# Relu and maximum of y in one vector instruction, and one inverse root for two norms

## The chip, the cores and the metric

The kernel runs on one core of one Trainium2 chip. The metric is the time of one execution in device microseconds (us); less is better. The engines are TensorE (PE in the rows), the vector engine (DVE), ScalarE (ACT) and GpSimd (POOL); each works through its own queue in order, and they wait for each other through semaphores. SyncE (SP) issues nearly all transfers.

## The reference

A block with 1024 rows of width 256 (32 batches of 32 rows). The first part sums a relu over all pairs of rows of a batch; the second is a feed-forward layer with quantised operands. In the kernel's terms:

```
c      = relu(cond @ W3.T + b3) @ Wc.T + b1
a, b   = v @ Wa.T, v @ Wb.T
s[i]   = sum over j of relu(a[i] + b[j] + c)
y      = relu(s @ W2.T + b2)
xq     = quantise(y * rsqrt(mean(y*y) + 1e-5))     # 127 / max(abs) per row, rounded
h      = gelu(silu(xq @ w1q.T + b1))
n      = (h - mean h) * rsqrt(var h + 1e-5) * g + b
out    = x + quantise(n * rsqrt(mean(n*n) + 1e-5)) @ w2q.T + b2
```

w1q and w2q are the weights rounded to -1, 0 or 1 times their mean size.

## The kernel before, in words

The 1024 rows are 8 tiles of 128 (t = 0 to 7, LAST = 7, TAIL = 4). A tile is 4 batches; its pair sums are 8 units (u = 0 to 7), one for a batch and a half of the width. For a unit TensorE writes 128 x 1024 sums a[i] + b[j] + c to PSUM (zps, line 330); the sum of their magnitudes is made by the vector engine (line 760) or, for units 2 and 5, by ScalarE (zabs, line 621) with GpSimd (half and fold, lines 1049 and 1053). The relu follows from half the sum of the value and its magnitude: sT (line 777) adds the linear part, and TensorE projects it to y (lines 357, 358).

The tiles are pipelined by hand. Each engine has one loop over t and u, and in it stand the steps of other tiles at fixed units: while the pair sums of tile t run, y and its scale belong to tile t-1, the product up to h, tanh (th), silu (hs) and gelu (hg) to t-2, the normalisation of h and of n to t-3, the quantised n, the product down and the result o to t-4. Rows for tile t+2 are projected (lines 290 to 296) and split into three parts for the exact sums. For t = 6 and 7 there are no more rows to project. Behind the loop each engine has a written-out tail for the tiles still under way.

The steps that matter here, per tile:

- y: ScalarE does relu (`relu_y`, line 568) and then the sum of squares (572). The vector engine takes the maximum (`peak_y`, 789). GpSimd makes rr1, the inverse root of the mean square, in two instructions (`inverse_root`, 1018 and 1020). The vector engine makes top1 (795), half1 (800), inv1 (801), c1 (805) and undeq1 (811); ScalarE quantises (578); GpSimd splits undeq1 into parts (1034 to 1040); TensorE transposes (369, 371).
- h: ScalarE makes tanh (594), the vector engine hs (818), ScalarE gelu (601) and the centred sum of squares (611). GpSimd makes rstd (`inverse_root`) and nmurs (`shift`, 1024). ScalarE normalises to hn (627); GpSimd multiplies by the gain (hw, 1062) and adds the offset (n, 1071). In the tail the vector engine does both (960, 969).
- n: ScalarE sums squares (634), the vector engine takes the maximum (823), GpSimd makes rr2 (`inverse_root` again), the vector engine the scales (795 to 805), ScalarE or in the tail the vector engine quantises (640, 830). TensorE transposes (403) and multiplies (411); the vector engine makes o (838) from that and xb, the residual that GpSimd prepares (1079). The two halves of the product up (385, 386) and the product down share PSUM, so the product up waits for o of an earlier tile, and the transposition of line 403 waits for hs.

Small per-row numbers (128 x 1) lie in columns of one tile, `cols`. Between its products TensorE does spare ones (line 315), which nobody reads.

## Time and profile before

| | us |
|---|---|
| median of 3 runs | 177.76 |
| the three runs | 174.58, 177.76, 185.87 |
| the profiled execution | 175.56 |
| its span, first to last instruction | 173.8 |

| engine | busy us | share of the span | instructions |
|---|---|---|---|
| PE | 129.4 | 74% | 1017 |
| DVE | 128.3 | 74% | 210 |
| ACT | 113.2 | 65% | 186 |
| POOL | 101.1 | 58% | 149 |

All the rows below are of the one profiled execution. A timeline row gives the start in us from the span's start, the duration, the engine, the line, the operation, what it writes and reads, the shapes, and in brackets how long the engine stood idle ahead of it and which work released it.

### The profile page before, as it was taken

The numbers are of one execution on the slowest core, as the hardware profiler recorded it, in microseconds if no ns is written. First come the engines' busy times: TensorE is split into PE (matmuls) and PEld (weight loads), VectorE is DVE, ScalarE is ACT, GpSimd is POOL, SyncE is SP. The second block draws the span as 40 slices with busy tenths as digits, with TensorE's granted clock in tenths as the row PEclk, the third lists the DMA queues.
The fourth block names the chain that finished last, engine by engine and source line by source line (L and its number), as shares of the span: only waits on it lengthen the run. The fifth ranks groups of instructions, "written<-read, shape, count | busy, mean of one in ns | idle before, by whom it ended". The sixth has DMA issues, their size and how long they took to land.

```text
span 173.8 us, 2992 instructions
## 1 busy us (share of the span) xinstructions
PE 129.4 (74%) x1017; PEld 88.4 (51%) x1024; DVE 128.3 (74%) x210; ACT 113.2 (65%) x186; POOL 101.1 (58%) x149
## 2 busy tenths in 40 slices
PE   1398825895989799699799989988599577490283
PEld 0265513673757476357566957754475353130162
DVE  0011656999798777829979997987888998779842
ACT  0331443644671959847897997998778796679651
POOL 0000000482653356697799889989989989692410
PEclk9999685899999999879999999999789999855569
DMA  5980389594364265059037405903921001012001
GB/s 132 258 253 0 91 132 331 156 252 159 91 115 100 75 123 111 0 153 179 6 91 141 104 7 150 149 0 91 185 92 62 0 0 60 6 30 60 0 30 60
DMA packets 22530, 17.53 MB, mean 101 GB/s; under 512 B 1154, under 2 KB 21963, under 8 KB 22516
## 3 DMA queue, kind: packets, MB, share of 16 engines
q1 hardware_dynamic: 22036, 17.13, 40.8%
q10 hardware_dynamic: 480, 0.22, 0.5%
q8 instruction: 8, 0.13, 0.3%
q14 instruction: 6, 0.05, 0.1%
HBM read 13.15 MB, written 4.19 MB: 100 GB/s over the span
## 4 chain that ended last, share of the span: by engine, by line
PE 29%; DVE 21%; ACT 16%; issue 14%; POOL 10%; DMA 8%; SPq 1%; DVEq 0%; POOLq 0%; ACTq 0%
DVE sabs L760 7%; PE zps L330 7%; DVE hs L818 3%; DMA stat<-scratch 3%; DMA w1raw<-in_L_cond_W_dram 3%; ACT hg L601 3%; POOL hw L1062 3%; PE abps L357 3%; ACT squares_n L634 2%; PE hps L315 2%; PE zps L411 2%; PE abps L290 2%; PE hps L385 2%; DVE t L866 2%; DMA scratch<-parts 2%
## 5 line engine op out<-in xcount | busy, mean ns | idle before, releaser
L760 DVE TENSOR_REDUCE sabs<-zps 128x32 f32<-128x1024 f32 x48 | 58.2, 1218 | 13.3 <-PE zps L330 13.3
L330 PE MATMUL zps<-c,stat 96*128 96x256 bf16 x256 | 40.9, 284 | 9.0 <-DMA stat<-scratch 5.4
L1049 POOL TENSOR_TENSOR half<-zabs 128x512 f32<-128x512 f32 x16 | 21.9, 1371 | 29.0 <-ACT zabs L621 28.3
L330 PEld LDWEIGHTS zps<-c,stat 96*128 96x128 bf16 x256 | 25.1, 101 | 15.2 <-issue 5.5
L621 ACT ACTIVATE zabs<-zps 128x1024 f32<-128x1024 f32 x16 | 16.3, 1017 | 11.6 <-PE zps L330 11.6
L315 PE MATMUL hps<-c,ident 128*128 128x256 bf16 x78 | 15.9, 287 | 0.0
L1020 POOL TENSOR_TENSOR cols<-cols,c 128x1 f32<-128x1 f32 x24 | 13.3, 555 | 2.0
L1071 POOL TENSOR_TENSOR n<-hw,lnbbc 128x1024 f32<-128x1024 f32 x6 | 14.1, 2349 | 0.2 <-issue 0.2
L1062 POOL TENSOR_TENSOR hw<-hn,lngbc 128x1024 f32<-128x1024 f32 x6 | 14.1, 2351 | 0.0
L1053 POOL TENSOR_TENSOR fold<-half 128x256 f32<-128x256 f32 x16 | 12.8, 801 | 1.3
L1018 POOL TENSOR_SCALAR cols<-cols 128x1 f32<-128x1 f32 x24 | 5.5, 231 | 11.1 <-ACT squares_h L611 3.8
L1012 POOL TENSOR_TENSOR parts<-rest,parts 128x512 bf16<-128x512 f32 x6 | 7.0, 1160 | 8.5 <-ACT parts L562 8.5
L594 ACT ACTIVATE th<-hps,cols 128x1024 f32<-128x1024 f32 x8 | 8.9, 1112 | 4.3 <-PE hps L386 4.1
L601 ACT ACTIVATE hg<-hs,cols 128x1024 f32<-128x1024 f32 x8 | 9.2, 1145 | 3.9 <-DVE hs L818 3.8
L290 PE MATMUL abps<-w1T,xT 128*128 128x256 f32 x32 | 10.3, 453 | 1.5 <-ACT xT L550 1.5
L823 DVE TENSOR_REDUCE cols<-n 128x1 f32<-128x1024 f32 x8 | 9.6, 1206 | 1.3 <-POOL n L1071 1.3
L784 DVE TENSOR_TENSOR rest<-abps,parts 128x512 f32<-128x512 f32 x8 | 5.5, 685 | 6.7 <-ACT parts L558 6.7
L385 PE MATMUL hps<-t1T,q1T 128*128 128x512 bf16 x25 | 9.1, 425 | 1.8 <-DVE o L838 0.8
L558 ACT ACTIVATE parts<-abps 128x512 bf16<-128x512 f32 x8 | 4.7, 587 | 8.7 <-PE abps L296 8.7
L357 PE MATMUL abps<-w2T,sT 128*128 128x256 f32 x32 | 9.3, 414 | 0.6 <-DVE sT L777 0.6
L818 DVE SCALAR_TENSOR_TENSOR hs<-th,hps 128x1024 f32<-128x1024 f32 x8 | 9.7, 1211 | 0.1
L634 ACT ACTIVATE squares_n<-n 128x1024 bf16<-128x1024 f32 x8 | 8.3, 1043 | 1.7 <-DVE n L969 1.7
(124 smaller groups left out, 283.2 us busy)
## 6 DMA issues: line engine op xcount, KB each, us to landing
stat<-scratch SPq DMA_DIRECT2D x16, 384.0 KB, 5.5
scratch<-parts SPq DMA_DIRECT2D x8, 384.0 KB, 2.7
xrow<-in_x_dram SPq DMA_DIRECT2D x8, 128.0 KB, 5.6
f1raw<-in_L_ffn_w_dram SPq DMA_DIRECT2D x1, 1024.0 KB, 7.2
f2raw<-in_L_ffn_w_dram SPq DMA_DIRECT2D x1, 1024.0 KB, 7.5
xres<-in_x_dram SPq DMA_DIRECT2D x8, 128.0 KB, 3.6
out_dram<-o SPq DMA_DIRECT2D x8, 128.0 KB, 1.7
lngbc<-in_L_ffn_ln_g_dram SPq DMA_DIRECT2D x1, 512.0 KB, 6.6
```

What stands on the lines that cost most here:

```text
L290: nc.tensor.matmul(abps[:, 1, :], xT[:, t % 2, c, :], w1T[:, VC + c, :], start=(c == 0), stop=(c == VC - 1))
L315: nc.tensor.matmul(spare, ident16[:, :], c16[:, 0:V], start=True, stop=True)
L330: last = nc.tensor.matmul(zv[:, ih * HB:(ih + 1) * HB, jh * HB:(jh + 1) * HB], stat[:, t % DEEP, b, ih, jh, vh * P:(vh + 1) * P], pairsel, ...
L357: nc.tensor.matmul(abps[:, 0, :], sT[:, t % 2, vh, :], w2T[:, vh, :], start=(vh == 0), stop=False)
L601: nc.scalar.activation(hg[:, t % 2, :], hs[:, :], ACT.Gelu, scale=col("half1", t), accum_out=col("hsum", t))\
L621: nc.scalar.activation(zabs[:, m % 2, :], zps[:, k % 2, :], ACT.Abs).then_inc(sm["zabs_sb"], 1)
L760: nc.vector.tensor_reduce(sabs[:, t % 2, vh, b * S:(b + 1) * S], zps[:, k % 2, :].rearrange("p (i j) -> p i j", j=S), axis=AX, op=ALU.add, ...
L818: nc.vector.scalar_tensor_tensor(hs[:, :], th[:, :], 1.0, hps[:, :, :].rearrange("p a c -> p (a c)"), ALU.add, ALU.mult)\
L1020: nc.gpsimd.tensor_tensor(col(out_name, t), col(var_name, t), neghalf, ALU.pow).then_inc(done, 1)
L1049: nc.gpsimd.tensor_tensor(half[:, :, :], src[:, :, 0:S // 2], src[:, :, S // 2:S], ALU.add).then_inc(sm["half_sb"], 1)
L1062: nc.gpsimd.tensor_tensor(hw[:, :], hn[:, t % 2, :], lngbc[:, :], ALU.mult).then_inc(sm["hw_sb"], 1)
L1071: nc.gpsimd.tensor_tensor(n[:, t % 2, :], hw[:, :], lnbbc[:, :], ALU.add).then_inc(sm["n_sb"], 1)
```

## The change

The vector engine now does relu of y out of PSUM and keeps the row maximum in the same instruction (`relu_y` takes the place of `peak_y`, at the same point of its queue); ScalarE keeps only the sum of squares, scaled to a mean. y gets a 257th column that holds sqrt(256 x 1e-5), so that its square adds epsilon, and the root of y needs one instruction on GpSimd. The sums for the variance of h (tile t) and for the mean square of n (tile t-1) lie side by side (`joint`), and one pair of instructions (`roots`) makes both roots. undeq1 is made from inv1 by a product and no longer from half1 by a reciprocal. On ScalarE the squares of n stand ahead of the quantisation of y.

```diff
-        yr = sb("yr", [P, 2, V])
+        yr = sb("yr", [P, 2, V + 1])
...
+        joint = sb("joint", [P, 4, 3, 2])
+        JOINT = {"hsq": (0, 0), "nsq": (0, 1), "hvar": (1, 0), "nvar": (1, 1), "rstd": (2, 0), "rr2": (2, 1)}
...
-            def relu_y(t):
-                act.wait_ge(sm["y_ps"], t + 1)
-                if t >= 2:
-                    act.wait_ge(sm["q1_sb"], t - 1)
-                nc.scalar.activation(yr[:, t % 2, :], abps[:, 0, :], ACT.Relu).then_inc(sm["yr_sb"], 1)
+            def square_y(t):
                 act.wait_ge(sm["yr_sb"], t + 1)
...
-                nc.scalar.activation(squares_y[:, :], yr[:, t % 2, :], ACT.Square, accum_out=col("ysq", t)).then_inc(sm["ysq_sb"], 1)
+                nc.scalar.activation(squares_y[:, :], yr[:, t % 2, :], ACT.Square, scale=V ** -0.5, accum_out=col("ymean", t))\
+                  .then_inc(sm["ysq_sb"], 1)
...
-                    if u == 1 and has(t - 1):
-                        relu_y(t - 1)
                     if has(t) and u in ACT_UNITS:
                         magnitudes(t, u)
+                    if u == 2 and has(t - 1):
+                        square_y(t - 1)
...
+                    if u == 6 and has(t - 3):
+                        square_n(t - 3)
                     if u == 6 and has(t - 1):
                         quantise_y(t - 1)
-                    if u == 6 and has(t - 3):
-                        square_n(t - 3)
...
-            def peak_y(t):
-                dve.wait_ge(sm["yr_sb"], t + 1)
-                nc.vector.tensor_reduce(col("ymax", t), yr[:, t % 2, :], axis=AX, op=ALU.max).then_inc(sm["ymax_sb"], 1)
+            def relu_y(t):
+                dve.wait_ge(sm["y_ps"], t + 1)
+                if t >= 2:
+                    dve.wait_ge(sm["q1_sb"], t - 1)
+                    dve.wait_ge(sm["ysq_sb"], t - 1)
+                nc.vector.tensor_scalar(yr[:, t % 2, 0:V], abps[:, 0, :], 0.0, None, ALU.max, ALU.max, accum_out=col("ymax", t))\
+                  .then_inc(sm["yr_sb"], 1)
...
-                nc.vector.reciprocal(col("undeq1", t), col("half1", t)).then_inc(sm["undeq1_sb"], 1)
+                nc.vector.tensor_scalar(col("undeq1", t), col("inv1", t), winv[:, 0:1], 2.0 * QMAX, ALU.mult, ALU.mult).then_inc(sm["undeq1_sb"], 1)
...
+            def root_y(t):
+
+                pool.wait_ge(sm["ysq_sb"], t + 1)
+                nc.gpsimd.tensor_tensor(col("rr1", t), col("ymean", t), neghalf, ALU.pow).then_inc(sm["rr1_sb"], 1)
+
+            def roots(t):
+
+                h, m = has(t), has(t - 1)
+                if h:
+                    pool.wait_ge(sm["hsq_sb"], t + 1)
+                if m:
+                    pool.wait_ge(sm["nsq_sb"], t)
+                src, var, root = (joint[:, t % 4, k, 1 - h:1 + m] for k in range(3))
+                nc.gpsimd.tensor_scalar(var, src, 1.0 / INNER, EPS, ALU.mult, ALU.add).then_inc(sm["var_sb"], 1)
+                pool.wait_ge(sm["var_sb"], t + 1)
+                nc.gpsimd.tensor_tensor(root, var, neghalf.to_broadcast([P, h + m]), ALU.pow).then_inc(sm["root_sb"], 1)
...
+            nc.gpsimd.memset(yr[:, :, V:V + 1], (EPS * V) ** 0.5).then_inc(sm["eps_sb"], 1)
...
-                    if u == 5 and has(t - 2):
-                        inverse_root(t - 2, "rstd", "hvar", "hsq", INNER, sm["hsq_sb"], sm["hvar_sb"], sm["rstd_sb"])
+                    if u == 6 and has(t - 2):
+                        roots(t - 2)
                         shift(t - 2)
-                    if u == 6 and has(t - 3):
-                        inverse_root(t - 3, "rr2", "nvar", "nsq", INNER, sm["nsq_sb"], sm["nvar_sb"], sm["rr2_sb"])
```

GpSimd's queue at the end of t = 5 and the start of t = 6 (in brackets what an instruction waits for; hsq and nsq are the sums of squares of h and n, ysq that of y), before:

```order
L1018 TENSOR_SCALAR cols<-cols 128x1 [waits hsq_sb]
L1020 TENSOR_TENSOR cols<-cols,c 128x1 [waits hvar_sb]
L1024 TENSOR_TENSOR cols<-cols 128x1 [waits rstd_sb]
L1018 TENSOR_SCALAR cols<-cols 128x1 [waits nsq_sb]
L1020 TENSOR_TENSOR cols<-cols,c 128x1 [waits nvar_sb]
L1079 TENSOR_TENSOR xb<-xres,fb2bc 128x256 [waits xres_in1]
L1012 TENSOR_TENSOR parts<-rest,parts 128x2x256 [waits spill1,mid_sb]
L1062 TENSOR_TENSOR hw<-hn,lngbc 128x1024 [waits n_sb,hn_sb]
L1018 TENSOR_SCALAR cols<-cols 128x1 [waits ysq_sb]
L1020 TENSOR_TENSOR cols<-cols,c 128x1 [waits yvar_sb]
L1071 TENSOR_TENSOR n<-hw,lnbbc 128x1024 [waits nsq_sb,q2_sb,hw_sb]
```
and now:

```order
L1035 TENSOR_SCALAR joint<-joint 128x2 [waits nsq_sb,hsq_sb]
L1037 TENSOR_TENSOR joint<-joint,c 128x2 [waits var_sb]
L1041 TENSOR_TENSOR cols<-cols,joint 128x1 [waits root_sb]
L1096 TENSOR_TENSOR xb<-xres,fb2bc 128x256 [waits xres_in1]
L1019 TENSOR_TENSOR parts<-rest,parts 128x2x256 [waits spill1,mid_sb]
L1079 TENSOR_TENSOR hw<-hn,lngbc 128x1024 [waits n_sb,hn_sb]
L1025 TENSOR_TENSOR cols<-cols,c 128x1 [waits ysq_sb]
L1088 TENSOR_TENSOR n<-hw,lnbbc 128x1024 [waits nsq_sb,q2_sb,hw_sb]
```
Two instructions for the root of n and one for that of y are gone; the first of the joint pair waits for both sums, and the shift of h, which stood ahead of n's root, stands behind it.

ScalarE's queue from the end of t = 5 into t = 6 (q<-yr is the quantised y, squares_n the squares of n, yr the relu of y), before:

```order
L578 ACTIVATE q<-yr,cols 128x256 [waits q1T_ps,c1_sb]
L634 ACTIVATE squares_n,cols<-n 128x1024 [waits nsq_sb,n_sb]
L562 ACTIVATE parts<-rest 128x2x256 [waits rest_sb]
L627 ACTIVATE hn<-hg,cols 128x1024 [waits hw_sb,nmurs_sb]
L586 ACTIVATE undeqT<-xps 9x128 [waits h_ps,q1T_ps]
L587 ACTIVATE q1T<-xps 128x256
L568 ACTIVATE yr<-abps 128x256 [waits q1_sb,y_ps]
L572 ACTIVATE squares_y,cols<-yr 128x256 [waits ysq_sb,yr_sb]
L621 ACTIVATE zabs<-zps 128x1024 [waits half_sb,z_ps]
L640 ACTIVATE q<-n,cols 128x1024 [waits q2T_ps,c2_sb]
L594 ACTIVATE th<-hps,cols 128x1024 [waits silu_sb,h_ps]
```
and now:

```order
L637 ACTIVATE squares_n,joint<-n 128x1024 [waits nsq_sb,n_sb]
L581 ACTIVATE q<-yr,cols 128x256 [waits q1T_ps,c1_sb]
L566 ACTIVATE parts<-rest 128x2x256 [waits rest_sb]
L630 ACTIVATE hn<-hg,cols,joint 128x1024 [waits hw_sb,nmurs_sb]
L589 ACTIVATE undeqT<-xps 9x128 [waits h_ps,q1T_ps]
L590 ACTIVATE q1T<-xps 128x256
L624 ACTIVATE zabs<-zps 128x1024 [waits half_sb,z_ps]
L574 ACTIVATE squares_y,cols<-yr 128x257 [waits ysq_sb,yr_sb]
L643 ACTIVATE q<-n,cols 128x1024 [waits q2T_ps,c2_sb]
L597 ACTIVATE th<-hps,cols 128x1024 [waits silu_sb,h_ps]
```
The squares of n have moved ahead of the quantisation of y, relu is gone, and the squares of y stand behind zabs.

The vector engine's queue in the tail (q<-n is the quantised n of tile 4, the rows of yr belong to the last tile), before:

```order
L838 SCALAR_TENSOR_TENSOR o<-hps,cols,xb 128x256 [waits o_out1,xb_sb,o_ps]
L830 TENSOR_SCALAR q<-n,cols 128x1024 [waits q2T_ps,c2_sb]
L789 TENSOR_REDUCE cols<-yr 128x1 [waits yr_sb]
L795 TENSOR_SCALAR cols<-cols 128x1 [waits ymax_sb,rr1_sb]
L800 TENSOR_SCALAR cols<-cols,wmean 128x1 [waits top1_sb]
L801 RECIPROCAL cols<-cols 128x1
L811 RECIPROCAL cols<-cols 128x1 [waits undeq_sb,inv1_sb]
L805 TENSOR_SCALAR cols<-cols 128x1 [waits inv1_sb]
L818 SCALAR_TENSOR_TENSOR hs<-th,hps 128x1024 [waits gelu_sb,tanh_sb]
```
and now:

```order
L845 SCALAR_TENSOR_TENSOR o<-hps,cols,xb 128x256 [waits o_out1,xb_sb,o_ps]
L837 TENSOR_SCALAR q<-n,cols 128x1024 [waits q2T_ps,c2_sb]
L795 TENSOR_SCALAR yr,cols<-abps 128x256 [waits ysq_sb,q1_sb,y_ps]
L802 TENSOR_SCALAR cols<-cols 128x1 [waits yr_sb,rr1_sb]
L806 RECIPROCAL cols<-cols 128x1 [waits top1_sb]
L810 TENSOR_SCALAR cols<-cols,wmean 128x1
L812 TENSOR_SCALAR cols<-cols 128x1 [waits inv1_sb]
L818 TENSOR_SCALAR cols<-cols,winv 128x1 [waits undeq_sb]
L825 SCALAR_TENSOR_TENSOR hs<-th,hps 128x1024 [waits gelu_sb,tanh_sb]
```
Relu with the maximum stands where the maximum stood, behind the quantised n; the inverse comes ahead of half1, and c1 ahead of undeq1.

## Rows read from the trace of the kernel before

**Rows 1.** The table of stretches: start:end, length, each engine's busy us, clock, DMA.
```profile
100.34:114.39 14.05, 13.53 (x122) 9.79 (x122) 12.79 (x24) 12.72 (x24) 12.89 (x18) 1.00 0.46 94
114.39:129.92 15.53, 12.35 (x110) 8.65 (x110) 12.49 (x23) 12.38 (x23) 14.26 (x22) 0.89 0.44 103
...
143.12:173.80 30.68, 15.60 (x86) 8.34 (x87) 21.51 (x42) 18.94 (x32) 15.23 (x26) 0.72 0.11 35
```

**Rows 2.** Waits from 114.39 to 143.12 us: who <- for whom: total, times, longest.
```profile
PE hps L403 <- DVE hs L818: 4.3, 2, 2.4
```

**Rows 3.** GpSimd's timeline from 114 us: start, us, engine, line, operation.
```profile
114.05 0.19 POOL L1018 TENSOR_SCALAR cols<-cols 128x1 f32<-128x1 f32 x1
...
115.24 0.19 POOL L1018 TENSOR_SCALAR cols<-cols 128x1 f32<-128x1 f32 x1
...
116.04 0.73 POOL L1079 TENSOR_TENSOR xb<-xres,fb2bc 128x256 f32<-128x256 f32 x1
...
120.27 0.19 POOL L1018 TENSOR_SCALAR cols<-cols 128x1 f32<-128x1 f32 x1
120.55 0.55 POOL L1020 TENSOR_TENSOR cols<-cols,c 128x1 f32<-128x1 f32 x1
```

**Rows 4.** The vector engine's timeline, middle stage and next; idle before in brackets.
```profile
107.78 1.21 DVE L818 SCALAR_TENSOR_TENSOR hs<-th,hps 128x1024 f32<-128x1024 f32 x1
...
116.88 0.48 DVE L838 SCALAR_TENSOR_TENSOR o<-hps,cols,xb 128x256 f32<-128x256 f32 x1 [0.24 <-POOL xb L1079]
...
121.13 0.21 DVE L795 TENSOR_SCALAR cols<-cols 128x1 f32<-128x1 f32 x1 [0.69 <-POOL cols L1020]
...
126.01 1.22 DVE L760 TENSOR_REDUCE sabs<-zps 128x32 f32<-128x1024 f32 x1 [0.78 <-PE zps L330]
```

**Rows 5.** The tensor engine's timeline from 114.39 us; idle before in brackets.
```profile
117.72 0.38 PE L385 MATMUL hps<-t1T,q1T 128*128 128x512 bf16 x1 [0.32 <-DVE o L838]
...
123.75 0.94 PE L403 MATMUL hps<-identh,q 128*128 128x128 f16 x8 [2.40 <-DVE hs L818]
...
138.51 0.61 PE L403 MATMUL hps<-identh,q 128*128 128x128 f16 x8 [1.88 <-DVE hs L818]
```

**Rows 6.** ScalarE's timeline from 100.34 us, one middle stage.
```profile
102.64 0.39 ACT L568 ACTIVATE yr<-abps 128x256 f32<-128x256 f32 x1
...
108.17 1.02 ACT L621 ACTIVATE zabs<-zps 128x1024 f32<-128x1024 f32 x1 [1.17 <-PE zps L330]
...
112.98 0.50 ACT L578 ACTIVATE q<-yr,cols 128x256 f16<-128x256 f32 x1
113.38 1.04 ACT L634 ACTIVATE squares_n<-n 128x1024 bf16<-128x1024 f32 x1
```

**Rows 7.** The vector engine's timeline in the tail.
```profile
145.47 2.35 DVE L830 TENSOR_SCALAR q<-n,cols 128x1024 f16<-128x1024 f32 x1
147.74 0.41 DVE L789 TENSOR_REDUCE cols<-yr 128x1 f32<-128x256 f32 x1
148.53 0.21 DVE L795 TENSOR_SCALAR cols<-cols 128x1 f32<-128x1 f32 x1 [0.39 <-POOL cols L1020]
...
161.65 1.44 DVE L969 SCALAR_TENSOR_TENSOR n<-hw,cols,lnbbc 128x1024 f32<-128x1024 f32 x1 [0.41 <-ACT q L640]
...
166.03 0.75 DVE L830 TENSOR_SCALAR q<-n,cols 128x1024 f16<-128x1024 f32 x1
```

**Rows 8.** GpSimd's timeline in the tail.
```profile
144.92 2.35 POOL L1062 TENSOR_TENSOR hw<-hn,lngbc 128x1024 f32<-128x1024 f32 x1
...
160.50 0.19 POOL L1018 TENSOR_SCALAR cols<-cols 128x1 f32<-128x1 f32 x1 [0.21 <-ACT squares_n L634]
```

**Rows 9.** The table of stretches in steps of 2 us: the granted clock is PEclk, second last but one.
```profile
124.00:126.00 2.00, 2.00 (x21) 1.63 (x19) 1.23 (x3) 1.97 (x5) 1.78 (x3) 0.50 1.08 198
```

**Rows 10.** ScalarE's timeline in the tail: squares of n of tile 4, then hn.
```profile
143.17 0.19 ACT L634 ACTIVATION_READ_ACCUMULATOR squares_n<-n 128x1 f32 x1
143.37 1.24 ACT L627 ACTIVATE hn<-hg,cols 128x1024 f32<-128x1024 f32 x1
```

More of the change, by code:

```diff
@@ L145, in build @@
         o = sb("o", [P, 2, V])
-        squares_y = sb("squares_y", [P, V], BF16)
+        squares_y = sb("squares_y", [P, V + 1], BF16)
         squares_h = sb("squares_h", [P, INNER], BF16)
         squares_n = sb("squares_n", [P, INNER], BF16)
-        NAMES = ["ysq", "ymax", "yvar", "rr1", "top1", "inv1", "c1", "half1", "undeq1", "hsum", "negmu", "hsq",
-                 "hvar", "rstd", "nmurs", "nsq", "nmax", "nvar", "rr2", "top2", "inv2", "c2", "deq2"]
+        NAMES = ["ymean", "ymax", "rr1", "top1", "inv1", "c1", "half1", "undeq1", "hsum", "negmu", "nmurs", "nmax", "top2", "inv2", "c2", "deq2"]
         cols = sb("cols", [P, 4, len(NAMES)])
+        joint = sb("joint", [P, 4, 3, 2])
+        JOINT = {"hsq": (0, 0), "nsq": (0, 1), "hvar": (1, 0), "nvar": (1, 1), "rstd": (2, 0), "rr2": (2, 1)}
         def col(name, t):
+            if name in JOINT:
+                row, which = JOINT[name]
+                return joint[:, (t + which) % 4, row, which:which + 1]
             k = NAMES.index(name)
@@ L577, in quantise_y @@
                     act.wait_ge(sm["q1T_ps"], t - 1)
-                nc.scalar.activation(q1[:, t % 2, :], yr[:, t % 2, :], ACT.Copy, scale=col("c1", t), bias=ROUND).then_inc(sm["q1_sb"], 1)
+                nc.scalar.activation(q1[:, t % 2, :], yr[:, t % 2, 0:V], ACT.Copy, scale=col("c1", t), bias=ROUND).then_inc(sm["q1_sb"], 1)
             def evac_q1(t):
@@ L732, in _ @@
             evac_q1(LAST - 1)
-            relu_y(LAST)
+            square_y(LAST)
             tanh_h(LAST - 1)
@@ L785, in split_rest, with scale_inverse, scale_final @@
                   .then_inc(sm["rest_sb"], 1)
-            def peak_y(t):
-                dve.wait_ge(sm["yr_sb"], t + 1)
-                nc.vector.tensor_reduce(col("ymax", t), yr[:, t % 2, :], axis=AX, op=ALU.max).then_inc(sm["ymax_sb"], 1)
+            def relu_y(t):
[5 more added lines that the diff above has]
+                  .then_inc(sm["yr_sb"], 1)
             def scale_top(t, rr, top, peak, rr_done, peak_done, done):
-                dve.wait_ge(rr_done, t + 1)
+                dve.wait_ge(rr_done, t + (2 if rr == "rr2" else 1))
                 dve.wait_ge(peak_done, t + 1)
                 nc.vector.tensor_scalar(col(top, t), col(peak, t), col(rr, t), TINY, ALU.mult, ALU.max).then_inc(done, 1)
-            def scale_inverse(t, top, inv, deq, which, top_done, done):
+            def scale_inverse(t, top, inv, top_done, done):
                 dve.wait_ge(top_done, t + 1)
+                nc.vector.reciprocal(col(inv, t), col(top, t)).then_inc(done, 1)
+            def scale_final(t, rr, top, inv, c, deq, which, inv_done, done):
                 nc.vector.tensor_scalar(col(deq, t), col(top, t), wmean[:, which:which + 1], (0.5 / QMAX, 1.0 / QMAX)[which], ALU.mult, ALU.mult)
-                nc.vector.reciprocal(col(inv, t), col(top, t)).then_inc(done, 1)
-            def scale_final(t, rr, inv, c, inv_done, done):
                 dve.wait_ge(inv_done, t + 1)
@@ L911, in _ @@
                     if u == 1 and o_:
-                        scale_final(t - 4, "rr2", "inv2", "c2", sm["inv2_sb"], sm["c2_sb"])
-                    if u == 2 and y:
-                        peak_y(t - 1)
+                        scale_final(t - 4, "rr2", "top2", "inv2", "c2", "deq2", 1, sm["inv2_sb"], sm["c2_sb"])
+                    if u == 1 and y:
+                        relu_y(t - 1)
                     if u == 3 and y:
-                        scale_top(t - 1, "rr1", "top1", "ymax", sm["rr1_sb"], sm["ymax_sb"], sm["top1_sb"])
+                        scale_top(t - 1, "rr1", "top1", "ymax", sm["rr1_sb"], sm["yr_sb"], sm["top1_sb"])
                     if u == 4 and has(t - 2):
```

52 lines of the change are left out of this document (23 added, 29 removed).

## The prediction

> **What bounds the kernel now.** I read the table of stretches first, cut at each sum sT (vector engine, line 777), since one sT follows the other once per tile. [rows 1] In the stretch from 100.34 us the tensor engine is busy 13.53 of 14.05 us, more than the others: it sets this stage. From 114.39 us the tiles no longer project new rows on the tensor engine; it falls to 12.35 us while GpSimd is busy 14.26 of 15.53. From 143.12 us on, 30.68 us, no engine is near full: this is the tail, a chain of waits. So what the change saves on GpSimd or ScalarE can count only in the stage from 114.39, the next one and the tail.
>
> Next, the waits between 114.39 and 143.12 us. [rows 2] The longest is the tensor engine's for hs (vector engine, line 818): 4.3 us in two waits. Then the timelines of that stage, engine by engine. On GpSimd the small steps run one behind another: root of h from 114.05 us, with shift behind it, root of n 115.24, residual xb 116.04, later root of y 120.27. [rows 3] The vector engine waits 0.24 us for xb before o and 0.69 for the root of y at 121.13, and behind that stand a reduction and hs. [rows 4] So hs is late because GpSimd is late, and the tensor engine stands 2.40 us before line 403 for hs. [rows 5]
>
> **What the change does, step by step.** The sums are in the time of the profiled execution, 175.56 us (span 173.80 and 1.76 around it).
>
> *GpSimd.* The y root loses its first instruction: 120.27 to 120.55, 0.28 us. The root of n goes into that of h: 115.24 to 116.04, 0.80 us. [rows 3] Against this the power handles two columns. One column takes 0.55 us, a multiply and add of the same size 0.19 [rows 3], so a second column costs x, between nothing (all of the 0.36 is spent once) and 0.36 (all per column); it can't cost less than one column. No row lies nearer to either end, so I take 0.18. Net per tile: 1.08 - 0.18 = 0.90 us. The Trainium skill (GPSIMD Engine Reference, Performance versus the Vector engine) puts elementwise work at about 2.6 cycles per element at 1.2 GHz, some 2 ns for a second column: an estimate of x near nothing, by which the sum below would be 0.2 to 0.5 us lower. The rows of one column neither confirm nor deny it for a power.
>
> *A wait is added.* The root of h now waits for the sum of squares of n too, and shift, hn on ScalarE and hw on GpSimd queue behind it. The squares of n now precede the quantisation of y: they start at about 112.98 in place of 113.38 [rows 6] and end, with the read of the accumulator, at about 114.1. The joint root starts there, as good as the 114.05 of before. The quantisation slips by about 1.1 us and ends at 114.5; the tensor engine transposes its result only behind the next sT, which begins at 114.39 [rows 1], so this is covered. The row after shift was the root of n at 115.24; with x = 0.18 shift now ends at about 115.4, and hn, which needs it, starts some 0.2 us later than before.
>
> *Relu.* ScalarE loses 0.39 us (at 102.64 [rows 6]), but the squares can't start before the vector engine has done relu, which stands where the peak of y stood, more than 1 us behind the place that relu had on ScalarE. Squares therefore go behind zabs, and with the work queued behind them (the copy of xT, the quantiser of n) tanh ends about 0.5 us later in each middle stage. It ended at 108.17 - 1.17 = 107.0 [rows 6] and will end at 107.5; the instruction that takes it, hs, starts at 107.78 [rows 4] behind the vector engine's own reduction. So 0.3 us are to spare. On the vector engine relu with the maximum replaces a reduction over the same 256 columns (0.41 us [rows 7]); no row shows a pass over PSUM that also keeps a maximum. The bounds are 0.41 (free) and 0.82 (as two passes); I take 0.45. The reciprocal that becomes a product adds 0.05, the reordered scale saves about 0.1 of each chain from peak to quantiser. Middle stages: nothing, in either direction.
>
> *Stage from 114.39.* xb comes at 115.5, not 116.04; output tile o no longer waits for it (116.88 [rows 4] becomes 116.3) and the tensor engine's 0.32 us of idle before line 385 goes [rows 5]. hw starts 0.55 earlier, at 117.3, the y root's power (hw's 2.35 [rows 8] and a step later) at 119.75, done 120.3, not 121.1. The vector engine takes it at 120.35 instead of 121.13 [rows 4]; the reduction and hs follow 0.8 us earlier, and so does line 403. With x from 0.36 to 0 this is 0.55 to 0.94.
>
> *Clock.* After the idle of 2.40 us the clock fell to its lower level, 1.2 GHz: the eight transposes took 0.94 us, and the granted clock from 124 to 126 us is 0.50; after 1.88 us of idle, at 138.51, they took 0.61, the speed of the upper level, 2.4 GHz. [rows 5, 9] The new idle is 2.40 + 0.32 - 0.8 = 1.9 us, nearest to the second row, so I take it that the clock holds. Then the vector engine doesn't wait 0.78 us for the next product (126.01 [rows 4]) and some 0.2 for the one behind: 1.0 us more. sT of the last tile then comes 1.8 us earlier (bounds 0.55 and 2.0).
>
> *Tail.* Here much of that is given back. Before, the last y root was ready for the vector engine at 148.53, and what set it was GpSimd's hw, which began at 144.92. [rows 7, 8] Now the last relu is in the vector engine's queue behind the quantisation of n, and that one took 2.35 us beside hw (145.47) where it takes 0.75 alone (166.03): it ended 0.55 us after hw. [rows 7, 8] The joint root starts when the squares of n end, 1.8 us earlier than 142.85 (143.35 [rows 10], less the 0.5 of the swap): 141.05. Its two instructions take 0.28 and 0.55 + 0.18, with 0.1 for the handover, so shift starts at 142.15 and lasts 0.2. Then hn runs 1.24 [rows 10], and hw is due at 143.65. The quantisation follows the same shift by another way: xb (0.73 [rows 3]) to 143.15, o (0.48 [rows 4], 0.40 to the next start) from 143.25, so it too is due at 143.65, within 0.1 us of hw. If hw is first: quantisation ends at 143.65 + 2.35 + 0.55 = 146.55, relu 147.0, squares 147.55, power 148.15, scale at 148.2: 0.3 us earlier than before. If the quantisation is first: relu 144.9, squares 145.4, hw ends 146.75, power 147.35, scale 147.4: 1.1 earlier. I take 0.7, between them. Beyond that point the tail is as before: the last root of h waits for n's squares, which before released the root of n at 160.50 [rows 8], and is ready 0.28 + 0.55 + 0.18 later, at 161.5, just when the offset could start anyway (161.65, held by the quantiser [rows 7]); the last scale saves 0.1.
>
> The Trainium skill says that GpSimd's SBUF interfaces are shared with the vector engine, and that instructions which use both of its ports, or read two inputs from SBUF, contend (GPSIMD Engine Reference, Specifications). The trace agrees: 2.35 us against 0.75. By that rule relu itself, read from PSUM, would not be held; only its place in the queue is against it.
>
> Sum: 0.7 + 0.1 = 0.8 us less, 174.8 for the profiled execution. The runs shown have a median of 177.76 (174.58 to 185.87); the middle of these three and the profiled one is (175.56 + 177.76)/2 = 176.7, and I set the forecast on that: 175.9 us.
>
> **The rivals.**
>
> *1. Slower: the joint root holds hw, hw holds relu.* If the clock still falls (sT only 0.55 earlier) and a second column costs 0.36, the root starts at 142.3, shift at 143.6, hw at 145.1; with hw first, relu ends at 148.45, the scale is read at 149.65: 1.1 us later than 148.53, and with 0.1 back 1.0 slower: 177.7. It decides from the point where hw of the last but two tile starts after 144.0 (4.55 us from its start to that scale). For it: xb and hn, which lead to the quantisation and to hw, hang on the same shift, so a later root moves both; against it: the clock held after the idle at 138.51. [rows 5]
>
> *2. Faster: GpSimd's relief counts in every tile.* 0.90 us in five tiles, 4.5 us: 172.2. For it: GpSimd is busy 12.89 of 14.05 us in the middle as well. Against it: the tensor engine's 13.53 us there have not changed. [rows 1]
>
> *3. The fused relu is no cheaper than two passes.* 0.82 us instead of 0.45 eats the 0.3 us of cover in four stages by about 0.1 each, and 0.4 in the tail: with the 0.8 gained, about nothing is left: 176.7.
>
> **How the numbers follow.** Forecast 0.5, its own range 175.0 to 176.9; rival 1 0.17, rival 2 0.22, rival 3 0.11. A measurement of this kernel tells about 2% (3.5 us) from no change. Rival 2 lies at 2.5%: most of its share, with a little of the forecast's where the clock gives more, makes faster 0.20; slower by over 2% needs rival 1 and a lower clock in another stage as well, 0.07; within 2%: 0.73. Range: from rival 2, 172.0, to rival 1 and the spread of the runs shown, 179.0.
>
> **What would show it.** Right: middle stages of 14.0 us; hs in the stage of the seventh tile 0.6 to 0.9 us after less waiting for the y root; line 403 after an idle of about 1.9 us at the upper clock; hn waiting for shift in each tile; in the tail the last relu directly behind a quantisation of n of over 2 us. The power with two columns gives x. Wrong: middle stages shorter than 13.5 us (rival 2), or hw in the tail after 144.0 less the stage's gain with the scale behind 148.5 (rival 1).

## The result, and the profile of the changed kernel

The forecast was 175.9 us, a little faster. The new kernel came out at a median of 176.94 us (175.31 to 183.67, 19 runs) against 174.96 us (173.09 to 185.87, 19 runs) of the kernel before: a ratio of 1.0097, 95% interval 1.0066 to 1.0127. The difference is within 2%, but on the other side of nothing. Ratios leave out runs over 1.5% above the fastest of their kernel; where a kernel's times spread widely, its median is given as well, since that spread is itself part of what follows.

The profiled execution of the new kernel took 175.31 us, span 173.5. It is the shortest of the 19, so its rows show the path of the change better than its usual time. The table of stretches, cut at sT (now line 780), first the stage t = 1 (43 to 58 us), then the two that answer to the first two of [rows 1], then the last stage of the loop and the tail:

```profile
42.79:58.32 15.53, 13.47 (x125) 9.96 (x125) 12.47 (x20) 6.41 (x10) 7.53 (x10) 0.89 0.41 85
100.30:114.52 14.22, 13.74 (x123) 9.73 (x122) 12.82 (x25) 12.45 (x22) 12.74 (x17) 1.00 0.46 93
114.52:127.70 13.18, 10.19 (x102) 6.96 (x102) 12.25 (x24) 11.62 (x20) 12.49 (x16) 1.00 0.52 122
127.70:141.29 13.59, 10.77 (x109) 7.63 (x107) 12.32 (x24) 11.14 (x19) 11.78 (x16) 1.00 0.06 19
141.29:173.50 32.21, 16.75 (x87) 8.90 (x87) 19.80 (x43) 18.73 (x30) 14.07 (x21) 0.68 0.10 33
```

The stage that took 15.53 us takes 13.18, and the last sT begins at 141.29 in place of 143.12: 1.83 us earlier, where 1.8 was forecast. That the two agree is in part luck. Only the stage t = 6 was in the forecast, and it is 2.35 us shorter. The first sT comes 0.47 us sooner, and t = 3 is 1.64 us shorter (13.65, before 15.29 at a granted clock of 0.89). Against this t = 1 is 2.06 us longer (13.47 before, 15.53 now at a granted clock of 0.89), t = 7 0.39 and t = 5 0.17. And the tail takes 32.21 instead of 30.68 [rows 1].

GpSimd's timeline in the stage from 114.52 (against [rows 3]):

```profile
114.41 0.19 POOL L1035 TENSOR_SCALAR joint<-joint 128x2 f32<-128x2 f32 x1 [0.80 <-ACT squares_n L637]
114.69 0.72 POOL L1037 TENSOR_TENSOR joint<-joint,c 128x2 f32<-128x2 f32 x1
115.49 0.19 POOL L1041 TENSOR_TENSOR cols<-cols,joint 128x1 f32<-128x1 f32 x1
115.63 0.73 POOL L1096 TENSOR_TENSOR xb<-xres,fb2bc 128x256 f32<-128x256 f32 x1
...
119.74 0.55 POOL L1025 TENSOR_TENSOR cols<-cols,c 128x1 f32<-128x1 f32 x1
```

The power with two columns takes 0.72 us and with one 0.55: x is 0.17, forecast 0.18. The joint root waits for the squares of n, as said, and xb comes at 115.63 (forecast 115.5), y's root at 119.74 (forecast 119.75).

TensorE's timeline before line 407 (line 403 of before), against [rows 5]:

```profile
123.16 0.61 PE L407 MATMUL hps<-identh,q 128*128 128x128 f16 x8 [1.88 <-DVE hs L825]
...
136.75 0.61 PE L407 MATMUL hps<-identh,q 128*128 128x128 f16 x8 [1.88 <-DVE hs L825]
```

The idle is 1.88 us, forecast 1.9, and in this execution the clock held behind both: eight transposes in 0.61 us, as at the upper level, 2.4 GHz, and a granted clock of 1.00 in both stages.

The tail on the vector engine, and GpSimd's hw beside it (against [rows 7, 8]):

```profile
143.80 0.74 DVE L837 TENSOR_SCALAR q<-n,cols 128x1024 f16<-128x1024 f32 x1
144.46 0.42 DVE L795 TENSOR_SCALAR_CACHE_REDUCE yr<-abps 128x256 f32<-128x256 f32 x1
144.80 0.08 DVE L795 DVE_READ_ACCUMULATOR yr<-abps 128x1 f32 x1
147.28 0.21 DVE L802 TENSOR_SCALAR cols<-cols 128x1 f32<-128x1 f32 x1 [2.40 <-POOL cols L1025]
```
```profile
143.97 2.77 POOL L1079 TENSOR_TENSOR hw<-hn,lngbc 128x1024 f32<-128x1024 f32 x1 [0.67 <-ACT hn L630]
```

The quantisation of n began 0.17 us ahead of hw and took 0.74, hw 2.77 instead of 2.35; the scale of the last y is read at 147.28 instead of 148.53. The relu with its maximum costs 0.42 and 0.08.

Behind that scale the tail is not as before. The last offset n and the last product down, in the new kernel:

```profile
160.49 1.68 DVE L976 SCALAR_TENSOR_TENSOR n<-hw,joint,lnbbc 128x1024 f32<-128x1024 f32 x1 [0.54 <-POOL joint L1037]
168.18 2.65 PE L415 MATMUL zps<-t2T,q2T 128*128 128x256 bf16 x16 [0.26 <-ACT q2T L650]
```
and that product in the kernel before:

```profile
169.09 1.96 PE L411 MATMUL zps<-t2T,q2T 128*128 128x256 bf16 x16 [0.49 <-ACT q2T L647]
```

The offset starts 1.16 us sooner but takes 1.68 us, before 1.44 [rows 7]; the product starts 0.91 sooner but takes 0.69 longer, at a granted clock of 0.50 until after 169 us (before, it was back at 1.00 by then). So the span is 0.3 us shorter, where 0.8 was forecast.

So in the stage t = 6 and up to the last scale of y the profiled path did what the forecast said, and the median still rose by 2 us. The question for the experiments was where these go: into the joint root's wait, into the relu, or into the clock.

### The profile page after: what moved, and what is told of

It reads as the page before. It is cut to its first block, busy times and chain, and to the rows that moved or that the text cites. A ratio compares the mean times of both kernels' runs of the same rounds, so it can differ in the third digit from the quotient of the medians.

```text
span 173.5 us, 2980 instructions
## 1 busy us (share of the span) xinstructions
PE 133.4 (77%) x1024; PEld 89.8 (52%) x1024; DVE 126.4 (73%) x218; ACT 110.2 (64%) x178; POOL 95.3 (55%) x128
## 4 chain that ended last, share of the span: by engine, by line
PE 36%; DVE 19%; DMA 13%; issue 13%; ACT 12%; POOL 4%; SPq 1%; DVEq 0%; POOLq 0%; ACTq 0%
PE zps L334 8%; DMA stat<-scratch 7%; DVE sabs L763 6%; PE hps L389 4%; PE abps L361 4%; DMA scratch<-parts 3%; PE hps L319 3%; PE abps L294 3%; DMA w1raw<-in_L_cond_W_dram 3%; PE zps L415 3%; PE hps L390 2%; ACT hg L604 2%; DVE hs L825 2%; ACT squares_n L637 2%; DVE t L873 2%
## 5 line engine op out<-in xcount | busy, mean ns | idle before, releaser
L389 PE MATMUL hps<-t1T,q1T 128*128 128x512 bf16 x32 | 10.4, 410 | 1.3 <-ACT q1T L590 0.8
L294 PE MATMUL abps<-w1T,xT 128*128 128x256 f32 x32 | 10.3, 452 | 0.9 <-ACT xT L554 0.9
L361 PE MATMUL abps<-w2T,sT 128*128 128x256 f32 x32 | 9.9, 435 | 0.6 <-DVE sT L780 0.6
L299 PE MATMUL abps<-w1T,xT 128*128 128x256 f32 x32 | 10.0, 442 | 0.0
L630 ACT ACTIVATE hn<-hg,cols,joint 128x1024 f32<-128x1024 f32 x6 | 7.4, 1238 | 3.2 <-POOL cols L1041 3.2
```

The lines of the kernel that those rows point to most:

```text
L294: nc.tensor.matmul(abps[:, 1, :], xT[:, t % 2, c, :], w1T[:, VC + c, :], start=(c == 0), stop=(c == VC - 1))
L361: nc.tensor.matmul(abps[:, 0, :], sT[:, t % 2, vh, :], w2T[:, vh, :], start=(vh == 0), stop=False)
L389: nc.tensor.matmul(hps[:, half, :], q1T[:, t % 2, c, :], t1T[:, c, cs], start=(c == 0), stop=False)
```

## The experiments

In all of them the kernel before was run beside, with medians of 174.97, 175.31, 175.29 and 175.19 us in the four groups. The groups ran on four chips, and the new kernel as it is ran in the first group only: the four runs of part 1 are one group, the first four of part 2 the next, then the relu alone with the added products, part 3 and, of part 4, the new kernel in the loop and in the tail, and last the other four. So medians of different groups, where they are compared below, are also medians of different chips. "Neither" means the new kernel without the joint root and without the relu on the vector engine: what is left are the column of epsilon, the product for a reciprocal and the reordered scale.

**1. Undoing one part at a time.** "both" is the new kernel again. "joint_only" puts the relu back on ScalarE:

```diff
-                dve.wait_ge(sm["y_ps"], t + 1)
...
-                nc.vector.tensor_scalar(yr[:, t % 2, 0:V], abps[:, 0, :], 0.0, None, ALU.max, ALU.max, accum_out=col("ymax", t))\
-                  .then_inc(sm["yr_sb"], 1)
+                dve.wait_ge(sm["yr_sb"], t + 1)
+                nc.vector.tensor_reduce(col("ymax", t), yr[:, t % 2, 0:V], axis=AX, op=ALU.max).then_inc(sm["ymax_sb"], 1)
```

"relu_only" gives each root its own two instructions again and undoes the swap of `quantise_y` and `square_n`; "neither" does both:

```diff
-                        roots(t - 2)
+                        root_h(t - 2)
                         shift(t - 2)
+                    if u == 6 and has(t - 3):
+                        root_n(t - 3)
```

Expected of both: 

> The changed kernel as it is, beside its parts on the same chip. Ratio to the kernel before about 1.01 on every theory (1.007 to 1.013 was measured). In the profile: the relu theory expects the squares of y behind zabs in each tile and, in the stage of the second tile, GpSimd's folds beside the clipping of the weights; the joint-root theory expects hn to wait for shift by about 1 us in the last stages; the clock theory expects the same order of work as in the first profile, but a stretch at the lower clock more (such as the one from 71 to 77 us in the kernel before), worth 1.3 to 1.6 us each.

Expected of joint_only: 

> Relu of y goes back to ScalarE ahead of zabs, and its maximum to a reduction of the vector engine; the joint root, the epsilon column and the new order of the scales stay. Relu theory (the squares of y behind zabs cost the time): faster than before, ratio 0.990 to 0.997. Joint-root theory (hn, held by the squares of n, costs it): ratio 1.008 or more. Clock theory: ratio within 0.5% of 1, and stages with equal order of work differ by 1.3 to 1.6 us between profiles.

Expected of relu_only: 

> The roots of h and n are two again, with the squares of n behind the quantisation of y; relu with the maximum on the vector engine, the epsilon column and the new order of the scales stay. Relu theory: ratio 1.008 or more, since GpSimd gets less relief too (0.28 us of 0.90). Joint-root theory: ratio 0.995 to 1.003. Clock theory: within 0.5% of 1.

Expected of neither: 

> Both are undone; the epsilon column, its one instruction less on GpSimd for the root of y (0.28 us), the inverse ahead of half1 and the product in place of a reciprocal stay. All theories: ratio 0.995 to 1.000; anything above 1.003 would put the loss on these small edits.

| kernel | median us (range, runs) | ratio [95%] |
|---|---|---|
| both | 177.12 (173.60 to 183.41, 12) | 1.0002 [0.9959, 1.0046] |
| joint_only | 177.07 (170.50 to 178.80, 12) | none (one run left) |
| relu_only | 175.42 (174.14 to 183.04, 12) | 1.0016 [0.9983, 1.0050] |
| neither | 174.55 (171.74 to 177.77, 6) | 0.9878 [0.9830, 0.9925] |

Two expectations were missed on every theory: "both" was to show 1.007 to 1.013, and by the ratio the rise of the first measurement did not come back (1.0002), only by the median (177.12 against 174.97); "neither" was to show 0.995 to 1.000 and shows 0.9878. By medians the joint root looked like the cause. But its shortest execution, 170.50, is the shortest of all in this group, and its mean clock was 0.919, against 0.855 to 0.892 in the other eleven: one run that suggests that the path is not long, but seldom run at the clock. TensorE's timeline of "both" says the same at the place that the prediction named:

```profile
121.90 1.01 PE L407 MATMUL hps<-identh,q 128*128 128x128 f16 x8 [1.88 <-DVE hs L825]
...
137.44 0.61 PE L407 MATMUL hps<-identh,q 128*128 128x128 f16 x8 [1.88 <-DVE hs L825]
```

The same program, the same idle of 1.88 us, and now eight transposes in 1.01 us; from 122 to 124 us the granted clock is 0.50, the lower level, 1.2 GHz:

```profile
122.00:124.00 2.00, 2.00 (x15) 1.60 (x15) 1.33 (x3) 2.00 (x4) 1.78 (x3) 0.50 1.15 188
```

Behind the second idle the transposes still took 0.61 us, but the clock fell in the products right after them: from 139 to 142 us it is 0.50. The two stages t = 6 and 7 of "both", which took 13.18 and 13.59 us in the first profile of the same program:

```profile
113.27:128.12 14.85, 12.39 (x100) 8.47 (x101) 12.43 (x25) 12.15 (x21) 13.91 (x20) 0.78 0.46 108
128.12:142.63 14.51, 12.31 (x109) 8.54 (x108) 12.35 (x24) 10.98 (x18) 10.86 (x14) 0.87 0.06 18
```

**2. The same four programs with TensorE kept busy.** Into the idle stretches go products of constants that nobody reads, as the kernel has them already between its products (line 319); the output is unchanged:

```diff
+                    if u == 1 and (t == 1 or t >= 3):
+                        warm(hps[:, 0, 0:V], 3)
...
+                    if u == 5 and t >= TILES - 2:
+                        warm(xps[:, 0:V], 12)
...
+            warm(hps[:, 0, 0:V], 9)
             transpose_q1(LAST - 1)
...
+            pe.wait_ge(sm["yr_sb"], TILES)
+            warm(abps[:, 1, :], 12)
             transpose_q1(LAST)
...
+            warm(abps[:, 1, :], 36)
             transpose_q2(LAST - 2)
+            warm(abps[:, 1, :], 18)
             down(LAST - 2)
```

Expected of the kernel before with them: 

> The kernel before, with products of constants into PSUM that nobody reads (as line 319 has them) put where TensorE waits: 3 in each tile ahead of the transposes of q1, 12 in each of the last two tiles ahead of line 403, and 9, 12, 36 and 18 at four places of the tail; nothing else differs and the output is the same. Clock theory (what the new kernel gains on its path is given back through a lower granted clock): the stages of the tiles t = 6 and 7 and the stage t = 3 show a granted clock of 0.95 or more, the tail more than 0.80, and the time comes out 2 to 5 us below the kernel before (170 to 173), with less spread. Path theory (the joint root's wait and the relu's place make the chain longer, whatever the clock): the clock rises in the same way, this run alone tells nothing; 170 to 175.

Of the new kernel: 

> The new kernel with the same added products at the same places as the warmed kernel before. Clock theory: with the clock held, the shorter path shows, 1 to 2 us less than the warmed kernel before, so 169 to 172, stages of t = 6 and 7 together 0.5 to 1.5 us shorter than there. Path theory: 1 to 2 us more than the warmed kernel before, with hn and the last top1 as late as in the profile of the new kernel.

Of the joint root alone: 

> The kernel with the joint root alone (Relu back on ScalarE, in its old place) and the same added products. Clock theory: within 0.5 us of the warmed new kernel plus or minus the relu's 0.5 us in the stage t = 1, that is 0 to 1 us below the warmed new kernel and 1 to 2.5 us below the warmed kernel before. Theory that the joint root itself costs 2 us: 1 to 2 us above the warmed kernel with neither part.

Of neither: 

> Neither the joint root nor the relu on VectorE, only the column of epsilon, the product in place of the second reciprocal and the reordered scale, with the same added products. Clock theory: 0 to 1 us below the warmed kernel before. Theory that the joint root costs 2 us: 1 to 2 us below the warmed kernel with the joint root alone.

Of the relu alone (run later): 

> The new kernel with the joint root and the swap of the two ScalarE steps undone, so that the relu on VectorE stands alone beside the eps column, the product and the reordered scale; with the added products of the earlier warmed kernels. It completes the square of four: with neither 171.14, the joint root alone 171.07, both 172.30. If the two parts are independent (joint root nothing, relu 1.2): 171.9 to 172.8. If the relu costs only where the joint root stands beside it: 170.8 to 171.4.

| kernel, with added products | median us (range, runs) | ratio to the kernel before as it is [95%] |
|---|---|---|
| before | 173.52 (171.22 to 174.29, 6) | 0.9867 [0.9801, 0.9934] |
| new (both parts) | 172.30 (171.65 to 173.29, 6) | 0.9837 [0.9790, 0.9885] |
| joint root alone | 171.07 (170.12 to 171.88, 6) | 0.9766 [0.9718, 0.9813] |
| neither | 171.14 (170.10 to 171.76, 6) | 0.9764 [0.9717, 0.9810] |
| relu alone | 174.32 (171.74 to 175.61, 12) | 0.9904 [0.9850, 0.9957] |

The spread of the new kernel shrinks from 9.8 us to 1.6, its median by 4.8 us, that of the kernel before by 1.8, and the sign turns: the new kernel is now 1.2 us below the old one by medians, though the two intervals overlap. The joint root costs nothing by these medians (171.07 against 171.14). Two expectations were missed: the kernel before came out above the 170 to 173 of the clock theory, and "neither" 2.4 us below it, where 0 to 1 was expected. These are the stretches t = 6, t = 7 and tail, first of the kernel before, then of the new one, both with the products:

```profile
112.77:127.13 14.36, 12.77 (x125) 8.93 (x124) 12.30 (x23) 12.30 (x22) 13.34 (x19) 1.00 0.47 111
127.13:140.87 13.74, 12.76 (x126) 9.04 (x123) 12.31 (x22) 11.31 (x18) 12.62 (x19) 1.00 0.06 21
140.87:172.50 31.63, 21.97 (x153) 14.77 (x153) 21.49 (x42) 18.82 (x32) 15.78 (x27) 0.89 0.11 34
```
```profile
113.23:126.41 13.18, 11.76 (x117) 8.19 (x116) 12.25 (x24) 11.63 (x20) 12.49 (x16) 1.00 0.54 122
126.41:140.38 13.97, 13.40 (x134) 10.03 (x131) 12.31 (x23) 11.06 (x19) 11.82 (x16) 1.00 0.07 20
140.38:170.70 30.32, 20.78 (x154) 13.96 (x153) 19.70 (x43) 18.64 (x30) 14.07 (x21) 0.94 0.11 35
```

At one clock the stage t = 6 is 1.18 us shorter: the transposes start 8.64 us behind the sT instead of 9.39, and the sT at its end waits 0.20 us for the last sum over a fold instead of 0.57. The 13.18 us are those of the new kernel's profile without the products, where the clock happened to hold, so the products themselves add nothing there. The kernel with neither part has 13.14, so the joint root isn't needed for it: the small edits bring it all. Of these y's shorter root takes 0.28 us per tile off GpSimd; it was not tried apart from the product and the reordered scale.

The relu alone was a miss of both expectations: 3.2 us above neither (the ratios, 0.9904 and 0.9764, are apart too), where beside the joint root it costs 1.2. Its tail shows a part of why. GpSimd's hw, then the vector engine's queue (line 850 is the quantisation of n, 808 the relu, 815 the scale; the last sT is at 141.19):

```profile
143.95 2.34 POOL L1093 TENSOR_TENSOR hw<-hn,lngbc 128x1024 f32<-128x1024 f32 x1
```
```profile
144.49 2.35 DVE L850 TENSOR_SCALAR q<-n,cols 128x1024 f16<-128x1024 f32 x1
146.76 0.41 DVE L808 TENSOR_SCALAR_CACHE_REDUCE yr<-abps 128x256 f32<-128x256 f32 x1
...
148.39 0.21 DVE L815 TENSOR_SCALAR cols<-cols 128x1 f32<-128x1 f32 x1 [1.21 <-POOL cols L1038]
```

hw comes first, the quantisation takes 2.35 us beside it, the relu stands behind that, and the scale is read 7.20 us behind the last sT. In the new kernel with the products it is 146.39 - 140.38 = 6.01: there the joint root hands n's root over together with h's, so the quantisation starts ahead of hw (142.90, 0.74 us). The joint root saves 1.2 us of what the relu costs in the tail, by these two executions. The whole tail of the relu alone is 32.51 us against 30.32; the 1.0 that is left may be the clock's (0.84 there, 0.94 in the other), which is not shown.

**3. The relu of the first tile back on ScalarE.** The stage t = 1 takes 13.95 us with the relu on the vector engine and 13.46 without, at a clock of 1.00 in both. GpSimd's timeline there in the new kernel's profile, and the vector engine's clipping of the weights beside it:

```profile
48.48 0.57 POOL L1025 TENSOR_TENSOR cols<-cols,c 128x1 f32<-128x1 f32 x1 [3.71 <-ACT squares_y L574]
49.02 1.28 POOL L1066 TENSOR_TENSOR half<-zabs 128x512 f32<-128x512 f32 x1
50.37 1.59 POOL L1070 TENSOR_TENSOR fold<-half 128x256 f32<-128x256 f32 x1
52.11 1.53 POOL L1066 TENSOR_TENSOR half<-zabs 128x512 f32<-128x512 f32 x1
```
```profile
51.41 1.10 DVE L875 TENSOR_SCALAR t<-t 128x2048 f16<-128x2048 f16 x1
```

The squares, behind the relu, come late; y's root and the folds slip onto the clipping (0.69 us in the kernel with the joint root alone, fold 0.72 there), both are slowed (in "both", where this stage ran at a clock of 1.00, 1.09 and 1.58), and TensorE waits 0.99 us for a sum, before 0.51. The edit does the first tile's relu at its old place:

```diff
+                    if u == 1 and t == 1:
+                        relu_first()
+                        square_y(0)
...
-                    if u == 2 and has(t - 1):
+                    if u == 2 and has(t - 1) and t > 1:
                         square_y(t - 1)
```

> The warmed new kernel with the relu of the first tile alone back on ScalarE (in its old place, squares right behind, a reduction for its maximum on VectorE). If 0.48 of the relu's cost comes from the stage t = 1, where y's root on GpSimd then falls behind the evacuation of the first weights on ScalarE and its folds beside VectorE's clipping of the second weights: that stage 13.47 in place of 13.95 and the time 0.3 to 0.6 below the warmed new kernel (171.7 to 172.0). If the cost lies in all stages or in the tail: that stage 13.47 as well, but the time within 0.2 of 172.3, since a later stage takes it back.

The stage took 13.47 us, as expected of its cause. The time did not follow: 172.64 us (170.62 to 173.68, 6 runs), ratio 0.9834 [0.9759, 0.9909]. That the 0.48 us are lost there is shown; that they count in the end is not. From the first sT on, its profile is 0.66 us shorter than that of the new kernel with the products (126.95 against 127.61), but in the profiles the first sT itself comes anywhere from 40.77 to 44.05 us, and that hides such a difference.

**4. In which stretch the clock is lost.** The new kernel with the added products in the loop alone, in the tail alone, ahead of line 407 in the last two tiles alone ("late"), and at u = 1 alone ("mid"); the kernel before with those of the loop, and the late ones.

In the loop: 

> The new kernel with the added products in the loop over the tiles alone, none in the tail. If the 4.8 us between the new kernel (177.1) and the warmed one (172.3) lie in the stages of the loop: 172.5 to 173.5, with stages of 13.2 and 14.0 us for t = 6 and 7. If they lie in the tail: 175.5 to 177.

In the tail: 

> The new kernel with the added products in the tail alone. If the clock's loss lies in the stages of the loop: 175.5 to 177, with a stage of 14.5 us or more at t = 6 or t = 7 or at t = 1 to 3 in most executions. If it lies in the tail: 172.5 to 174.

Late: 

> The new kernel with 12 added products ahead of line 407 in each of the last two tiles, and none elsewhere. If the new kernel loses its time because the clock falls after the 1.88 us of idle there: 173.5 to 175, stages of 13.2 and 13.6 to 14.0 us for t = 6 and 7. If it is lost in the earlier stages: 176 to 177.5, stages t = 6 and 7 as long as without them.

Mid: 

> The new kernel with the 3 added products in the tiles t = 1 and 3 to 7 alone, ahead of the transposes of q1. If the late idles cost the time: 175.5 to 177.5, with a stage of 14.4 us or more at t = 6 or 7. If the earlier stages cost it: 173.5 to 175, all stages up to t = 5 at a granted clock of 1.00.

The kernel before, late: 

> The kernel before with the same 12 products in each of the last two tiles. Its idle there is 2.40 and 1.88 us, and the clock fell after the first in its profile. If GpSimd sets its tail, as the profile of the warmed kernel before suggests, most of what the stage wins is lost again behind the last sT: 174 to 175, at least as long as the new kernel with them. If not: 172.5 to 173.5, shorter than the new kernel with them.

The kernel before, in the loop: 

> The kernel before with the added products in the loop alone. If the path of the new kernel is 0.8 us shorter once the clock holds in the loop: 174 to 175, against 173.5 of the new kernel with them. If the new kernel's path is not shorter: 172.5 to 173.5.

| added products | new, median us (range, runs) | ratio [95%] | before, median us | ratio [95%] |
|---|---|---|---|---|
| none | 177.12 (173.60 to 183.41, 12) | 1.0002 [0.9959, 1.0046] | 174.97 | |
| tail | 178.29 (176.71 to 183.49, 6) | 1.0147 [1.0044, 1.0250] | not run | |
| mid | 175.16 (173.99 to 178.50, 12) | 1.0006 [0.9960, 1.0052] | not run | |
| late | 174.43 (173.03 to 178.33, 12) | 0.9991 [0.9950, 1.0033] | 175.14 (173.50 to 183.26, 12) | 1.0029 [0.9988, 1.0070] |
| loop (mid and late) | 173.47 (172.74 to 176.25, 6) | 0.9896 [0.9840, 0.9953] | 174.06 (172.88 to 178.65, 12) | 0.9945 [0.9904, 0.9986] |

The loss lies in the loop: on one chip the new kernel has 0.9896 with the products of the loop and 1.0147 with those of the tail, and the intervals are apart. By medians the 24 late products take 2.7 us off the new kernel and nothing off the old; the mid ones take 2.0, more than the 0 to 1.6 or so expected where the late idles are the whole cause. By the ratios neither does anything alone (0.9991 and 1.0006 against 1.0002), so these two gains show in the medians only: above 176 us lie 8 of 12 runs without products, 1 of 12 with the late and 4 of 12 with the mid ones.

The granted clock of the stages shows where it is lost. The idle of 1.88 us stands fifteen times in the profiles of the kernels without late products. In four cases the stage it lies in ran at 1.00 and took 13.14 to 13.59 us; in eleven the clock fell in the idle or behind it, to 0.77 to 0.88 over the stage, which then took 13.79 to 15.17 us. With the late products, which leave 0.56 to 1.09 us of idle, all twenty stages t = 6 and 7 of ten profiles ran at 1.00. In the same way t = 1 or t = 3 lost the clock in six of the nine profiles without the mid products (15.13 to 16.03 us instead of 13.65 to 13.95, once 19.91), and none of the stages t = 1 to 5 in the nine with them.

Why the old kernel gains nothing from the late products, its profile with them suggests: it gives the stages' gain back behind the last sT. There t = 6 and 7 take 28.13 us instead of 28.73, but the tail 32.19 instead of 30.68: GpSimd's hw begins 2.46 us behind the last sT where it began 1.80, as was expected if GpSimd sets that tail, and the clock may have the rest. With the products in the tail alone, both late idles of 1.88 us lost the clock in one execution:

```profile
123.87 0.80 PE L411 MATMUL hps<-identh,q 128*128 128x128 f16 x8 [1.88 <-DVE hs L834]
138.27 1.01 PE L411 MATMUL hps<-identh,q 128*128 128x128 f16 x8 [1.88 <-DVE hs L834]
```

With the clock held in the loop the new kernel is 0.6 us below the old by medians; with it held in the tail too, 1.2. Each is within the intervals' width, so that the new path is the shorter one is not shown by the times; the sign is the same.

## Why the prediction was wrong

**Right, by the rows.** *GpSimd*: x, the place of xb and of y's root. *A wait is added*: hn waits for the joint root's shift in four of six tiles, 3.2 us in all, and mostly the squares of n set it; in the stage from 114.52 hn starts 0.4 us later behind the sT, forecast 0.2. *Stage from 114.39*: the transposes of line 407 start 8.64 us behind the sT, before 9.36, so 0.72 us sooner where 0.8 was forecast. *Relu*: 0.42 + 0.08 us against 0.45; in the middle stage tanh ended at 107.30 (forecast 107.5) and hs began at 107.92, behind the vector engine's own reduction. *Tail*, up to the last scale of y: the second of the two orders worked out there, quantisation first, in the new kernel's profile.

**The step that failed: Clock.** It read one execution: fallen behind 2.40 us of idle, held behind 1.88 [rows 5], "so I take it that the clock holds". The idle was forecast well; what it does to the clock was not. Behind 1.88 us the clock fell in eleven of fifteen stages. For the program of the new kernel itself it held twice in one execution (13.18 and 13.59 us) and fell twice in another (14.85 and 14.51). A row from one execution said that it can hold, not that it does. The step booked a gain of 1.0 us and had no term for a loss. It also looked at one stage alone: t = 1 and t = 3, which the prediction put at "nothing, in either direction", lost the clock in six of nine profiles, for about 1.5 us or more each. With the products of the whole loop the new kernel has 0.9896 of the time before, with those of the tail alone 1.0147.

**A second step that missed: Tail.** "Beyond that point the tail is as before" did not hold. The last n takes 1.44 us in all eight profiles without the joint root and 1.67 or 1.68 in the ten with it, a cost of 0.24 that the sum left out. What the last product loses to the clock differs between executions (2.65 us here, 2.14 in "both").

**A term that was missed.** "Middle stages: nothing" overlooked the stage t = 1, where the weights' clipping is the neighbour of the folds: 0.48 us. The joint root adds 0.17 in the stage from 100.30 (14.22 us, also with that root alone; 14.05 with the relu alone). With the added products, t = 7 is 0.23 us longer than in the old kernel. So of the 1.18 us of t = 6 only 0.36 are left at the last sT (97.29 us behind the first, in the old kernel 97.65).

**The base.** The forecast was set on 176.7, between a median of three runs and the profiled one. Over 19 runs the kernel before has 174.96. From there the forecast change of 0.8 would have given 174.2; with the clock held in the loop, 0.6 is what the medians show.

**The rivals.** *Rival 1* named a time, 177.7, near the measured one, by a mechanism that the new kernel does not have: hw started at 143.97, just inside its limit of 144.0 (though past 142.2, which is 144.0 less the stage's gain, as the signs of being wrong have it), and the scale came at 147.28, not behind 148.5. The mechanism is real: it is the tail of the relu alone, where the scale comes 1.2 us later behind the last sT. By the Trainium skill (GPSIMD Engine Reference, Specifications) the vector engine and GpSimd can contend for shared SBUF interfaces; the trace agrees, 2.35 against 0.74 us for one quantisation, by which of the two started first. *Rival 2*: stages of 14.05 and 14.22 us rule it out. *Rival 3*: 0.50 us is not 0.82.

**What came out of the parts.** At a held clock, by medians: small edits 173.52 - 171.14 = 2.4 us faster, joint root nothing, relu beside it 1.2 slower, sum 1.2 faster. The prediction gave GpSimd's relief mostly to the joint root (0.80 of 1.08 us); the small edits did the work, the 0.28 of y's root among them. Without the relu and with the added products, 171.07 to 171.14 us is 2.3 to 2.4% below the kernel before, and the best version found; 1.3% come from the added products alone.

**Open.** Why the clock falls behind an idle in one execution and holds behind the same idle in the next is not settled. Nor is why by medians the old kernel loses less through the clock than the new one (1.8 against 4.8 us), though without added products it was profiled only once. The Trainium skill (TensorE: Matmul & The Clock Gate, Part 1) says that the gate goes by an activity window that runs free of the program; by that rule the same idle could fall either way from run to run, as the rows show, but no run here shows the window itself.

## What to carry to other kernels

A profile is one execution: where a term hangs on TensorE's clock after an idle near the length at which it has once held and once fallen, price both and give each a chance, in every stage that has such an idle. A change that shortens the path of the other engines can lose what it saves through the granted clock; to see whether it did, run both kernels with idle TensorE filled, and compare those. And when an instruction moves to another engine, look at what stands beside it in the stages that differ from the rest, the first ones too.

## What the runs showed of the hardware

- The same program has a granted clock of 0.855 to 0.919 over its span from run to run, and takes 170.50 to 178.80 us ("joint_only", 12 runs); with TensorE's idle filled the spread was 1.8 us (6 runs).
- Behind the same idle of 1.88 us the granted clock held in four stages and fell in eleven, in some only after the first products behind it had run at the upper level.
- GpSimd's power takes 0.55 us for one column and 0.72 for two. The Trainium skill (GPSIMD Engine Reference, Performance versus the Vector engine) gives some 2.6 cycles per element at 1.2 GHz, an estimate of 2 ns for the second column; here the measurement decides.
- Of hw on GpSimd and the quantisation on the vector engine, the one that starts first keeps its time: hw first, 2.34 us and the quantisation 2.35; quantisation first by 0.17 us, 0.74 and hw 2.77.
